# Values two steps behind their scores in a causal attention core, and negated maxima written from another queue

### What does this kernel compute?

```python
x = x + 0.5 * _L0_ffn_ref(_layernorm(x), ...)        # mixture of experts
x = x + _L0_attn_ref(_layernorm(x), ...)             # the layer of the change
x = x + 0.5 * _L0_ffn_ref(_layernorm(x), ...)
x = x + 0.5 * _L1_ffn_ref(_layernorm(x), ...)
x = x + _L1_attn_ref(_layernorm(x), ...)
x = x + 0.5 * _L1_ffn_ref(_layernorm(x), ...)

def _L0_attn_ref(hidden_states, w_qkv, b_qkv, w_dense, b_dense):
    ...
    scores = jnp.einsum('bqhd,bkhd->bhqk', q, k) * SM_SCALE
    scores = jnp.where(mask[None, None], scores, jnp.finfo(scores.dtype).min)   # causal
    probs = jax.nn.softmax(scores, axis=-1)
    ctx = jnp.einsum('bhqk,bkhd->bqhd', probs, v).reshape(B, S, HIDDEN)
    return jnp.einsum('bsh,oh->bso', ctx, w_dense) + b_dense
```

### What was edited?

Values are taken two steps behind their scores instead of one, with three probability buffers instead of two; reading, turning and normalising the output move one step later with them. GpSimd no longer writes the negated maxima: SyncE does, and its loop of stack loads is unrolled so that the loads of group g+2 stand between the two writes around group g. In GpSimd's order the copy of the group's values goes behind the first mask.

```diff
@@ -1701,7 +1701,8 @@
             left = sb("left", [P, TC, QPK])
             neg_parts = [sb(f"neg_parts{h}", [P, TC, MROWS, QPK], BF16) for h in range(NCH)]
             neg_turned = [sb(f"neg_turned{h}", [MROWS * QPK, CH], BF16) for h in range(NCH)]
-            prob = [sb(f"prob{s}", [P, QPK, CH]) for s in range(2)]
+            PROBS = 3
+            prob = [sb(f"prob{s}", [P, QPK, CH]) for s in range(PROBS)]
             out_t = sb("out_t", [P, CH])
             inv = sb("inv", [P, TC, QPK])
             sc = [pb(f"sc{s}", [P, CH]) for s in range(BANKS)]
@@ -1713,7 +1714,7 @@
             first_q_in = sem("first_q_in")
             mx_done, mx_read, neg_chain, neg_done, neg_turn, neg_read = (
                 sem("mx_done"), sem("mx_read"), sem("neg_chain"), sem("neg_done"), sem("neg_turn"), sem("neg_read"))
-            neg_in = [m.gpsimd_dma_semaphore(f"neg_in{h}", KV * MROWS * 16)[0] for h in range(NCH)]
+            neg_in = [sem(f"neg_in{h}") for h in range(NCH)]
             sc_done, exp_done, v_ready, pv_done = sem("sc_done"), sem("exp_done"), sem("v_ready"), sem("pv_done")
             masked, no_later_in = sem("masked"), sem("no_later_in")
             po_read, out_turn, inv_done, ctx_done = sem("po_read"), sem("out_turn"), sem("inv_done"), sem("ctx_done")
@@ -1757,11 +1758,26 @@
                     sp.dma_start(no_later[:, :], m.dram["later"]).then_inc(no_later_in, 16)
                     sp.dma_start(wd_raw[:, :, :], m.dram["w_dense"][:, 0:KT // 2, :]).then_inc(dense_in, 16)
                     sp.dma_start(b_out[:, :], m.dram["b_dense"].rearrange("(a h) -> a h", a=1).broadcast_to([P, H])).then_inc(dense_in, 16)
-                    with sp.Fori(1, KV) as g:
-                        sp.wait_ge(stack_in, g * (16 * LOADS) - 16 * LOADS // 2)
-                        load(g)
-                    sp.wait_ge(wd_ready, KT // 2)
-                    sp.dma_start(wd_raw[:, :, :], m.dram["w_dense"][:, KT // 2:KT, :]).then_inc(dense_in, 16)
+                    def put_maxima(gn, h):
+                        sp.wait_ge(neg_read, gn * NCH + h + 1)
+                        for a in range(MROWS):
+                            sp.dma_start(qs[STACK + a:STACK + a + 1, gn * QG:(gn + 1) * QG].rearrange(
+                                "a (h s) -> a h s", h=QPK)[:, :, h * CH:(h + 1) * CH],
+                                neg_turned[h][a * QPK:(a + 1) * QPK, :]).then_inc(neg_in[h], 16)
+
+                    for g in range(KV):
+                        if g == 0:
+                            load(1)
+                            put_maxima(0, 0)
+                        put_maxima(g, 1)
+                        if g + 2 < KV:
+                            sp.wait_ge(stack_in, (g + 2) * (16 * LOADS) - 16 * LOADS // 2)
+                            load(g + 2)
+                        if g == KT // 2:
+                            sp.wait_ge(wd_ready, KT // 2)
+                            sp.dma_start(wd_raw[:, :, :], m.dram["w_dense"][:, KT // 2:KT, :]).then_inc(dense_in, 16)
+                        if g + 1 < KV:
+                            put_maxima(g + 1, 0)
 
                 @block.gpsimd
                 def _(pool):
@@ -1788,13 +1804,6 @@
                         nc.gpsimd.tensor_tensor(neg_parts[h][:, :, 2, :], left[:, :, :], neg_parts[h][:, :, 1, :],
                                                 ALU.subtract).then_inc(neg_done, 1)
 
-                    def put_maxima(gn, h):
-                        pool.wait_ge(neg_read, gn * NCH + h + 1)
-                        for a in range(MROWS):
-                            pool.dma_start(qs[STACK + a:STACK + a + 1, gn * QG:(gn + 1) * QG].rearrange(
-                                "a (h s) -> a h s", h=QPK)[:, :, h * CH:(h + 1) * CH],
-                                neg_turned[h][a * QPK:(a + 1) * QPK, :]).then_inc(neg_in[h], 16)
-
                     def values(g):
                         pool.wait_ge(pv_done, g * NS + 1)
                         nc.gpsimd.tensor_copy(v_now[:, :, :], v_all[:, :, g:g + 1, :].rearrange(
@@ -1805,7 +1814,7 @@
                         c, kb = STEPS[u]
                         o = kb * P - c * CH
                         pool.wait_ge(exp_done, g * (NS * QPK) + ((u + 1) * QPK + BANKS))
-                        nc.gpsimd.affine_select(prob[u % 2][:, :, o:o + P], prob[u % 2][:, :, o:o + P], [[0, QPK], [1, P]],
+                        nc.gpsimd.affine_select(prob[u % PROBS][:, :, o:o + P], prob[u % PROBS][:, :, o:o + P], [[0, QPK], [1, P]],
                                                 ALU.is_ge, 0.0, base=0, channel_multiplier=-1).then_inc(masked, 1)
 
                     def prepare_dense(g):
@@ -1825,25 +1834,20 @@
                     def group(g, first, more):
                         if not first:
                             split_maxima(g, 1)
-                        values(g)
                         for u in range(NS):
                             if u in DIAGONAL:
                                 mask(g, u)
-                            if u == 1 and not first:
-                                put_maxima(g, 1)
+                            if u == 0:
+                                values(g)
                             if u == C0 - 1 and more:
                                 split_maxima(g + 1, 0)
-                            if u == C0 + 2 and more:
-                                put_maxima(g + 1, 0)
                             if u == C0 + 3:
                                 prepare_dense(g)
 
                     nc.gpsimd.memset(ks[STACK:STACK + MROWS, :], 1.0).then_inc(ones_done, 1)
                     pool.wait_ge(ones_done, 1)
                     split_maxima(0, 0)
-                    put_maxima(0, 0)
                     split_maxima(0, 1)
-                    put_maxima(0, 1)
                     for g in range(KV):
                         group(g, g == 0, g < KV - 1)
 
@@ -1897,7 +1901,7 @@
                         o = max(0, kb * P - c * CH)
                         for h in range(QPK):
                             last = nc.tensor.matmul(po[2 * HD * h:2 * HD * (h + 1), o:CH], v_now[:, kb, :],
-                                                    prob[u % 2][:, h, o:CH], start=(kb == 0), stop=(kb == (c + 1) * TC - 1))
+                                                    prob[u % PROBS][:, h, o:CH], start=(kb == 0), stop=(kb == (c + 1) * TC - 1))
                         last.then_inc(pv_done, 1)
 
                     def turn_output(g, c):
@@ -1915,14 +1919,14 @@
                                 scores(g, u, h)
                                 if more:
                                     maximum(g + 1, UPS * u + h)
-                                if h == 2 and u >= 1:
-                                    values(g, u - 1)
+                                if h == 2 and u >= 2:
+                                    values(g, u - 2)
                                 elif h == 2 and not first:
-                                    values(g - 1, NS - 1)
+                                    values(g - 1, NS - 2 + u)
                             if u == 1 and not first:
                                 pe.wait_ge(ctx_done, g * NCH)
                                 turn_maxima(g, 1)
-                            if u == 2 and not first:
+                            if u == 3 and not first:
                                 pe.wait_ge(neg_read, g * NCH + 2)
                                 turn_output(g - 1, 1)
                             if u == C0 + 1 and more:
@@ -1949,6 +1953,7 @@
                     with pe.Fori(1, KV - 1) as g:
                         group(g, False, True)
                     group(KV - 1, False, False)
+                    values(KV - 1, NS - 2)
                     values(KV - 1, NS - 1)
                     pe.wait_ge(ctx_done, KV * NCH)
                     turn_output(KV - 1, 1)
@@ -1970,17 +1975,17 @@
                         for u in range(NS):
                             c, kb = STEPS[u]
                             o = max(0, kb * P - c * CH)
-                            if some(g * NS + u):
-                                act.wait_ge(pv_done, g * NS + u)
+                            if some(g * NS + u - 1):
+                                act.wait_ge(pv_done, g * NS + u - 1)
                             for h in range(QPK):
                                 act.wait_ge(sc_done, g * (NS * QPK) + (u * QPK + h + 1))
-                                nc.scalar.activation(prob[u % 2][:, h, o:CH], sc[(u * QPK + h) % BANKS][:, o:CH], ACT.Exp,
+                                nc.scalar.activation(prob[u % PROBS][:, h, o:CH], sc[(u * QPK + h) % BANKS][:, o:CH], ACT.Exp,
                                                      scale=SCALE).then_inc(exp_done, 1)
                                 if u == 2 and h == 0 and not first:
                                     read_maxima(g, 1)
-                            if u == 0 and not first:
+                            if u == 1 and not first:
```

(4 more changed lines are left out.)

### What does the profiler show before the change?

The page is one execution under the profiler, slowest core; times in us unless marked ns, Lnnn a source line. Parts: engine busy times, 40 slices in busy tenths (PEclk is TensorE's granted clock), DMA queues, the critical chain, the costliest instruction groups (busy, mean ns, idle before and its releaser), DMA issues. The chain is left out here.

```text
span 1274.5 us, 21579 instructions
## 1 busy us (share of the span) xinstructions
PE 1097.4 (86%) x5654; PEld 717.9 (56%) x5655; DVE 905.9 (71%) x1775; ACT 704.8 (55%) x1218; POOL 566.7 (44%) x582
## 2 busy tenths in 40 slices
PE   4969999999194899999997787999999947878597
PEld 3847777777182233333333675677777735467454
DVE  5869888887575888888860666888888847444632
ACT  3238787887143177777775131787888824424142
POOL 4335666664556244443331225566666545140200
PEclk9979999999596599999998888999999977989889
DMA  9367899764615550000000183789995561000001
GB/s 351 114 220 185 218 243 286 174 114 60 192 50 155 104 99 19 1 1 1 1 1 1 63 309 111 236 196 258 275 222 103 83 156 67 1 1 1 0 1 66
DMA packets 62798, 151.01 MB, mean 118 GB/s; under 512 B 12224, under 2 KB 17024, under 8 KB 58240
## 3 DMA queue, kind: packets, MB, share of 16 engines
q1 hardware_dynamic: 37440, 95.17, 22.3%
q0 software_dynamic: 22592, 50.27, 20.3%
q10 hardware_dynamic: 2688, 4.65, 1.1%
HBM read 104.89 MB, written 44.97 MB: 118 GB/s over the span
## 5 line engine op out<-in xcount | busy, mean ns | idle before, releaser
L811 POOL DMA_INDIRECT moe_acc_rows<-xn,moe_token_of x94 | 208.0, 2213 | 146.3 <-ACT xn L886 131.1
L923 DVE TENSOR_TENSOR moe_w_lo<-moe_raw,moe_w_hi 128x1536 fp32r<-128x1536 f32 x94 | 165.4, 1759 | 62.9 <-ACT moe_w_hi L874 62.7
L1977 ACT ACTIVATE causal_prob<-causal_sc 128x512 f32<-128x512 f32 (+3 forms) x384 | 166.8, 492 | 70.3 <-PE causal_sc L1882 69.7
L874 ACT CAST moe_w_hi<-moe_raw 128x1536 fp32r x94 | 138.7, 1475 | 78.0 <-issue 76.4
L1864 PE MATMUL causal_mx<-ks,causal_qs 96*128 (+4 forms) x384 | 131.4, 353 | 23.0 <-DMA causal_qs<-causal_parts 16.5
L831 PE MATMUL moe_gu<-moe_w_hi,xt_hi 128*128 128x512 f32 x282 | 148.4, 526 | 0.6 <-DVE moe_w_lo L923 0.6
L1882 PE MATMUL causal_sc<-causal_qs,ks 99*128 (+3 forms) x384 | 120.2, 333 | 1.9 <-ACT causal_prob L1977 1.7
L831 PE MATMUL moe_gu<-moe_w_hi,xt_lo 128*128 128x512 f32 x282 | 111.8, 396 | 0.0
L831 PE MATMUL moe_gu<-moe_w_lo,xt_hi 128*128 128x512 f32 x282 | 110.9, 393 | 0.0
L826 PE MATMUL moe_gu<-moe_raw,xn 128*128 x188 | 98.0, 603 | 5.0 <-ACT moe_w_hi L874 5.0
L1808 POOL TENSOR_SCALAR_AFFINE_SELECT causal_prob<-causal_prob 128x512 f32<-128x512 f32 x64 | 40.9, 639 | 115.9 <-ACT causal_prob L1977 115.5
(11 more groups left out here) (317 smaller groups left out, 2724.5 us busy)
## 6 DMA issues: line engine op xcount, KB each, us to landing
moe_raw<-in_w_gu SPq DMA_DIRECT2D x34, 1024.0 KB, 6.1
moe_raw<-in_w_down SPq DMA_DIRECT2D x34, 512.0 KB, 8.2
causal_qs<-causal_parts SPq DMA_DIRECT2D x45, 128.0 KB, 3.6
moe_acc_rows<-moe_zeros SPq DMA_DIRECT2D x2, 2304.0 KB, 14.7
moe_acc_rows<-x SPq DMA_DIRECT2D x18, 256.0 KB, 2.0
moe_xn_rows<-xn SPq DMA_DIRECT2D x2, 2048.0 KB, 10.7
x<-moe_acc_rows SPq DMA_DIRECT2D x16, 256.0 KB, 6.8
xn<-moe_acc_rows ACTq DMA_DIRECT2D x16, 256.0 KB, 7.2
```

What stands on the lines that cost most here:

```text
L811: pool.indirect_dma_start(acc_rows[a], bass.IndirectOffsetOnAxis(ap=token_of[:, b - 3:b - 2].bitcast(U32), axis=0), out_rows[(b - 3) % OUT ...
L874: nc.scalar.copy(w_hi[1 - s][:, :, :], raw[:, bass.ds(at + SPLIT_AT, GU_COLS - SPLIT_AT)].rearrange("p (k n) -> p k n", k=SPLIT)).then_inc ...
L923: nc.vector.tensor_tensor(w_lo[1 - s][:, :, :], raw[:, bass.ds(at + SPLIT_AT, GU_COLS - SPLIT_AT)].rearrange("p (k n) -> p k n", k=SPLIT), ...
L1977: nc.scalar.activation(prob[u % 2][:, h, o:CH], sc[(u * QPK + h) % BANKS][:, o:CH], ACT.Exp, scale=SCALE).then_inc(exp_done, 1)
```

### How long did it take before?

| what | value |
|---|---|
| profiled execution, its own time | 1276.3 us |
| its span | 1274.5 us |
| attention core, first to last exponential start | 439.6 to 686.9 us |
| TensorE matmul busy, whole span | 1097.4 us (86%) |
| VectorE busy, whole span | 905.9 us (71%) |
| ScalarE busy, whole span | 704.8 us (55%) |
| GpSimd busy, whole span | 566.7 us (44%) |

### Did it help?

Change in run time: -0.47%.

| | before | after |
|---|---|---|
| median of 5 runs | 1275.37 us | 1269.85 us |
| profiled execution, its span | 1274.5 us | 1266.3 us |
| core, first score to last copy of an output | 249.46 us | 244.65 us |

The ratio of the times is 0.9953 (95% interval 0.9940 to 0.9967): faster by 5.5 us, under 1% of the time, a quarter of the 22 us that were forecast, and outside the range. The spans differ by more than the times; 2.5 us of that lie ahead of the core's first score, in code that the change doesn't touch, so the core's own 4.8 us are the figure to explain.

What follows compares the result with a forecast made beforehand. The prediction took TensorE's mask waits to hold the core, with VectorE as the next limit. About 19 us from seven groups, plus 4 in the last, less 1 at the tail, made 22 us: 1254 us, range 1244 to 1267.

Steps and rivals of the forecast that it cites:

- the waits for masks: Causal core, middle group: 2.4 us of TensorE weight loads held by GpSimd's mask; with values two steps behind, should nearly vanish.
- the floor: Middle group's next limit: VectorE's 27.0 us of work plus some handshakes, so a group of 28 to 28.5 us.
- the price of the masks: TensorE in a middle group: everything behind values waits when they wait for a mask, 2.4 us a group of weight loads.
- The 2.5 to 3 us that were forecast for each of seven groups: Causal core, every group but the last: time won as VectorE becomes the limit, about 19 us in all.
- VectorE and ScalarE starve behind the masks: Middle group: behind a held TensorE, VectorE waits 3.3 us for maxima products and ScalarE 9.1 us for scores; should nearly vanish.
- masks no longer queue behind GpSimd's own writes: GpSimd's order in the core: masks no longer stand behind its own DMA writes; no size given.
- The last group: Last of eight groups, without maxima: values wait for masks 6.8 us in weight loads, 4.6 in products; 4 us won.
- The value product added at the tail: End of the core: one more value product, costing under 1 us.
- The clock: Granted clock, already 1.00 before the change: nothing expected from it.
- The rival that was named: Second half's maxima, written by SyncE, land late: 4 us in each of eight groups, kernel at 1285 us; chance slower 0.04.
- a modelled figure: TensorE's busy time in a middle group, 29.7 of 31.0 us, taken as modelled with overlaps, so no engine counted as full.

### Why was the prediction wrong?

The change sends values two steps behind their scores and moves the writes of the maxima from GpSimd to SyncE. The forecast was 22 us less; measured were 5.5 us less, 1275.37 to 1269.85 us.

The main cause: the waits for masks were worth little time to begin with, and the floor under a group lies higher than was forecast. With the masks left out of the kernel before altogether, and its order kept, its core became 5.5 us shorter, 249.46 to 243.92 us, and a middle group (six of the eight) 0.44 us, 31.42 to 30.98. With VectorE's maxima and ScalarE's exponentials taken over half of their columns only, a middle group still took 29.87 us, where 28 to 28.5 had been forecast with all of the columns. The change made the core 4.8 us shorter.

A hole, below, is the time from the start of one product of TensorE to the start of the next, beyond what that product takes when nothing is awaited.

Step by step:

- That the waits for masks vanish was right: from 2.4 to 0.2 us of weight loads in a middle group, and from 6.8 to 1.4 us in the last.
- That these waits were the price of the masks was wrong. A weight load waits while products ahead of it still run, so its wait is not TensorE's hole. The waits of the products themselves stood in the same answer (kernel before, 533 to 564 us):
```profile
PE causal_po L1899 <- POOL causal_prob L1808: 0.8, 1, 0.8
```
  By the starts of the products, masks held TensorE 1.05 us a middle group, not 2.4. The Trainium skill, in TensorE: Matmul & The Clock Gate (Step-by-step: what each phase is for), says that weight loads can be pulled ahead of matmuls in flight while matmuls keep their order. The trace agrees: six weight loads waited for masks in that stretch, 2.4 us together, and one product, 0.8 us. Of the 1.05 us in turn only part is won, because other holes open: without masks, the holes ahead of scores grew from 0.37 to 1.15 us.
- The step that failed is the floor, that VectorE's 27.0 us plus handshakes make a group of 28 to 28.5 us. TensorE's own work, spaced as it runs when nothing is awaited, is by an estimate from the starts of its products already 28.1 us of the 31.4. With VectorE's maxima and ScalarE's exponentials both halved, a middle group still took 29.87 us, in the old order and in the new alike; with the maxima alone halved it took 30.30 us in the changed kernel, so VectorE's pace was worth 1.0 us there, and it was no floor at 28. The 2.5 to 3 us that were forecast for each of seven groups were not there; the changed kernel's middle groups won some 0.12 us each, 0.31 in the one where TensorE's loop over the groups is left, and 0.92 in all six.
- That VectorE and ScalarE starve behind the masks was wrong too: their waits stayed, 3.3 to 3.0 us and 9.1 to 9.2 us, and with the masks left out of the kernel before ScalarE still waited 8.6 us. ScalarE's longer waits stand behind the value products themselves, as three rows of the changed kernel show for one:
```profile
525.66 1.07 PE L1903 MATMUL causal_po<-causal_prob,causal_v_now 128*32 128x512 f32 x8
526.65 0.39 PE L1886 MATMUL causal_sc<-causal_qs,ks 99*128 x1
...
527.08 1.28 ACT L1982 ACTIVATE causal_prob<-causal_sc 128x512 f32<-128x512 f32 x4 [0.83 <-PE causal_sc L1886]
```
  A wide value product keeps TensorE 1 us from the next score, and ScalarE is idle 0.83 us for it, mask or no mask.
- That masks no longer queue behind GpSimd's own writes was named and given no time. With SyncE's writes alone, and values one step behind, a middle group took 31.05 us, 0.37 less than before: most of the 0.44 us that masks cost there, and better than the full change's 31.30.
- The new order has a price that was not seen. The kernel without masks has 2.83 us of holes in a middle group, the changed kernel 3.24. Of these, 0.44 us stand at the start of a group, behind a short value product instead of a wide one, and about 0.28 of the 0.44 go with the jump of TensorE's loop: where the loop is entered, without a jump back, these 0.28 us are missing in the same trace. That is about what the changed kernel's 31.30 us lie above 31.05. It is read from the rows; the loop unrolled was not tried.
- The last group was forecast to win 4 us and won 2.65: right in kind, two thirds in size. With the two-step order alone, the writes left with GpSimd, it won 2.62, with SyncE's writes alone 0.36.
- The value product added at the tail was counted at up to 1 us and cost nothing, since it runs while the last mask is awaited; the first group, which hands that product on, won 1.24 us that were not forecast. The clock, of which nothing was expected, gave none of that: the granted clock of the first group was 0.94 before and 0.92 after, and that of the middle groups 1.00 in both.
- The rival that was named, maxima landing late from SyncE at 4 us a group, did not come: in a middle group no wait for them is listed, and in the last one 0.4 us.

That TensorE was busy 29.7 of 31.0 us stood in the profile, and was set aside as a modelled figure. The Trainium skill, in Perfetto Trace Analysis (Identifying the Most-Contended Engine), says that matmul busy time is no good measure of how close TensorE is to its limit, because pipelined instructions of TensorE look smaller in the trace. In this trace it is no good measure either, but the other way: 30.1 us busy in a group of 31.4, of which an estimated 28.1 are own work. The starts of the products, in the same trace, would have told that some 3.35 us of holes, from all causes together, were there to win in a middle group, and that masks made 1.05 of them.

### What carries over to other kernels?

Before a wait is priced, look at the starts of the products on the engine that runs in order: the hole is the spacing beyond what an unhindered product takes, and the sum of all holes is an estimate of the most that a better order can give (here 3.35 us of a group of 31.4 us, of which the change won some 0.12). A wait that is taken away comes back in part as other waits, so a run with the awaited work left out tells what the waits are worth in that order before anything is restructured (here 0.44 us a group, where 2.4 us of waits were listed). When an order is moved by a step, look also at what now stands ahead of a loop's jump, and at the two ends of the pipeline, the first group and the last, where here four fifths of the gain lay (3.89 of 4.81 us).

### What did the runs show of the hardware that was not expected?

At the start of a group in TensorE's loop stood 0.44 us of holes behind a value product of 0.64 us, and about 0.02 us behind one of 1.07 us. At the loop's entry, without a jump back, 0.15 of the 0.44 were left. The branch itself is recorded with 0.21 us where it is taken and with 0.08 us where the loop is left. The same stack loads (the queries') are recorded on SyncE with 0.33 us each where its loop issues them (median 326 ns) and with 0.42 us (422 ns) where they are unrolled with constant addresses. No wait listed in the core names these loads.
